# Splitting the index rows of a one-hot MLP kernel into a first group of 16 and the other 32

### Which function is being tuned?

```python
oh = jax.nn.one_hot(z, 48, dtype=float32).reshape(4096, 48 * 48)   # z: (4096, 48) int32
x = relu(bn1(oh @ w1.T + b1))                                      # w1: (512, 2304)
x = relu(bn2(x @ w2.T + b2))                                       # w2: (256, 512)
for i in range(2):
    r = x
    h = relu(bn(x @ rw1[i].T + rb1[i]))                            # 256 x 256
    h = bn(h @ rw2[i].T + rb2[i])
    x = relu(h + r)
return (x @ wout.T + bout).reshape(-1)
```

### What does the change do?

The index load is split: the first 16 rows are loaded ahead of w1, the other 32 behind the two halves of chunk 0. `z_exact` becomes two buffers, of 16 and of 32 rows; VectorE casts the first and POOL the second. POOL's iota for `pick_index` and its memset of `z_exact` are split in two each. TensorE spreads group 0 ahead of chunk 0, with two fills behind it, and groups 1 and 2 between chunks 0 and 1, behind a wait for POOL's cast. The fill behind the second half of chunk 0 is dropped.

```diff
--- before.py
+++ after.py
@@ -96,8 +96,9 @@
         table_probe = sb("table_probe", [1, 1])
 
 
-        z_rows = sb("z_rows", [N, TB], I32)
-        z_exact = sb("z_exact", [P, TB], BF16)
+        z_rows = sb("z_rows", [NG, TB], I32)
+        z_rest_rows = sb("z_rest_rows", [N - NG, TB], I32)
+        z_exact = sb("z_exact", [P, 2, TB], BF16)
 
 
         pick_index = sb("pick_index", [P, GROUPS, CG, NG], I32)
@@ -114,6 +115,8 @@
         odd_ps = [psum(f"odd_ps{m}") for m in range(M2)]
 
         z_in = sem("z_in")
+        z_rest_in = sem("z_rest_in")
+        z_rest_exact_ready = sem("z_rest_exact_ready")
         z_cleared = sem("z_cleared")
         z_exact_ready = sem("z_exact_ready")
         pick_index_set = sem("pick_index_set")
@@ -162,10 +165,12 @@
                 chunks = slice(W1_FIRST[i], W1_FIRST[i] + W1_LOADS[i])
                 sp.dma_start(w1_raw[:, chunks, :], w1_t[:, chunks, :]).then_inc(w1_in[i], 16)
 
-            sp.dma_start(z_rows[:, :], z_t).then_inc(z_in, 16)
+            sp.dma_start(z_rows[:, :], z_t[:NG, :]).then_inc(z_in, 16)
             for k in range(HALVED):
                 for h, cols in enumerate(HALVES):
                     sp.dma_start(w1_raw[:, k, cols], w1_t[:, k, cols]).then_inc(w1_half_in[k][h], 16)
+                if k == 0:
+                    sp.dma_start(z_rest_rows[:, :], z_t[NG:, :]).then_inc(z_rest_in, 16)
             for i in range(len(W1_LOADS)):
                 load_w1(i)
             sp.dma_start(vectors[:, :, :], bn_vectors).then_inc(vectors_in, 16)
@@ -185,10 +190,18 @@
             nc.gpsimd.iota(cat_index[:, :], [[P, CGROUPS]], base=0,
                            channel_multiplier=1).then_inc(cat_index_set, 1)
 
-            nc.gpsimd.iota(pick_index[:, :, :, :], [[NG, GROUPS], [0, CG], [1, NG]], base=0,
+            nc.gpsimd.iota(pick_index[:, 0, :, :], [[0, CG], [1, NG]], base=0,
                            channel_multiplier=-1).then_inc(pick_index_set, 1)
-
-            nc.gpsimd.memset(z_exact[:, :], 0.0).then_inc(z_cleared, 1)
+            nc.gpsimd.iota(pick_index[:, 1:, :, :], [[NG, GROUPS - 1], [0, CG], [1, NG]],
+                           base=0, channel_multiplier=-1).then_inc(pick_index_set, 1)
+
+            nc.gpsimd.memset(z_exact[:, 0, :], 0.0).then_inc(z_cleared, 1)
+            nc.gpsimd.memset(z_exact[:, 1, :], 0.0).then_inc(z_cleared, 1)
+
+            pool.wait_ge(z_rest_in, 16)
+            pool.wait_ge(z_cleared, 2)
+            nc.gpsimd.tensor_copy(z_exact[:N - NG, 1, :],
+                                  z_rest_rows[:, :]).then_inc(z_rest_exact_ready, 1)
 
         @block.tensor
         def _(pe):
@@ -197,6 +210,11 @@
                 return nc.tensor.matmul(fc1_ps[m][:, :], w[:, k, cols], onehot[:, k % SLOTS, :],
                                         start=first, stop=last)
 
+            def spread(g):
+                nc.tensor.matmul(z_ps[g][:, :], pick[:, g, :, :].rearrange("n c g -> n (c g)"),
+                                 z_exact[:, min(g, 1), :], start=True,
+                                 stop=True).then_inc(z_spread, 1)
+
             def fill(count):
                 for _ in range(count):
                     nc.tensor.matmul(odd_ps[1][:, :FILL], one_w, one_rows[:, :FILL],
@@ -213,7 +231,7 @@
                     for m in blocks:
                         last = fc1_product(m, k, w1_lo, False, False)
 
-                    if k == 0:
+                    if k == 0 and h == 0:
                         fill(1)
                 last.then_inc(onehot_used, 1)
 
@@ -259,11 +277,13 @@
                 nc.tensor.matmul(odd_ps[1][:, :], one_w, one_rows, start=True, stop=True)
             pe.wait_ge(pick_ready, 1)
             pe.wait_ge(z_exact_ready, 1)
-            for g in range(GROUPS):
-                nc.tensor.matmul(z_ps[g][:, :], pick[:, g, :, :].rearrange("n c g -> n (c g)"),
-                                 z_exact[:, :], start=True, stop=True).then_inc(z_spread, 1)
-            fill(1)
-            for k in range(HALVED):
+            spread(0)
+            fill(2)
+            fc1_halved_chunk(0)
+            pe.wait_ge(z_rest_exact_ready, 1)
+            for g in range(1, GROUPS):
+                spread(g)
+            for k in range(1, HALVED):
                 fc1_halved_chunk(k)
             for k in range(HALVED, TAIL_START):
                 fc1_chunk(k)
@@ -398,12 +418,12 @@
             dve.wait_ge(cat_step, 1)
             nc.vector.tensor_copy(cats[:, :], cat_shifted[:, :]).then_inc(cat_step, 1)
 
-            dve.wait_ge(pick_index_set, 1)
+            dve.wait_ge(pick_index_set, 2)
             nc.vector.tensor_scalar(pick[:, :, :, :], pick_index[:, :, :, :], 0, None,
                                     ALU.is_equal).then_inc(pick_ready, 1)
             dve.wait_ge(z_in, 16)
             dve.wait_ge(z_cleared, 1)
-            nc.vector.tensor_copy(z_exact[:N, :], z_rows[:, :]).then_inc(z_exact_ready, 1)
+            nc.vector.tensor_copy(z_exact[:NG, 0, :], z_rows[:, :]).then_inc(z_exact_ready, 1)
             dve.wait_ge(cat_step, 2)
             for k in range(HALVED):
                 make_onehot(k)
```

### What did one profiled run look like?

How to read it: one execution, slowest core, us unless ns; L and a number is a source line. 1 busy time by engine, 2 the same in 40 slices (tenths; PEclk the granted TensorE clock), 3 DMA queues, 4 the chain that set the end, 5 groups by cost and what they waited for, 6 DMA issues and landing times.

```text
span 63.5 us, 725 instructions; the slowest of 8 cores (63.2 to 63.7 us)
## 1 busy us (share of the span) xinstructions
PE 59.7 (94%) x260; PEld 46.7 (74%) x260; DVE 30.3 (48%) x60; ACT 26.5 (42%) x49; POOL 1.3 (2%) x7
## 2 busy tenths in 40 slices
PE   5967999999999999999999999999999999999960
PEld 1224788888888888888888888888888888888410
DVE  3339977799999999997800000000000145005500
ACT  5315333718668730001000666050455455664570
POOL 6200000000000000000000000000000000000000
PEclk9999999999999999999999999999999999999999
DMA  0779999999997994000000000000000000000000
GB/s 0 134 192 153 224 257 271 306 352 310 310 364 253 374 374 183 8 0 0 0 0 0 0 0 0 0 0 0 0 10 0 0 0 0 0 0 0 0 0 1
DMA packets 2089, 6.47 MB, mean 102 GB/s; under 512 B 500, under 2 KB 1014, under 8 KB 1958
## 3 DMA queue, kind: packets, MB, share of 16 engines
q1 hardware_dynamic: 2086, 6.43, 34.2%
HBM read 6.43 MB, written 0.00 MB: 101 GB/s over the span
## 4 chain that ended last, share of the span: by engine, by line
PE 89%; DMA 4%; DVE 2%; ACT 1%; issue 1%; DVEq 0%
PE fc_ps L197 52%; PE fc_ps L248 16%; PE even_ps L248 11%; PE odd_ps L248 5%; DMA z_rows<-z_t 4%; PE odd_ps L286 2%; PE fc_ps L286 1%; DVE onehot L355 1%; ACT y_row L343 1%; DVE z_exact L406 1%; PE even_ps L263 1%; PE odd_ps L202 0%; DVEq L351 0%
## 5 line engine op out<-in xcount | busy, mean ns | idle before, releaser
L197 PE MATMUL fc_ps<-onehot,w_hi 128*128 128x512 f32 x72 | 21.5, 396 | 0.4 <-DVE onehot L355 0.4
L197 PE MATMUL fc_ps<-onehot,w_lo 128*128 128x512 f32 x72 | 21.2, 392 | 0.0
L197 PEld LDWEIGHTS fc_ps<-onehot,w_hi 128*128 128x128 f32 x72 | 13.3, 188 | 3.5 <-DVE onehot L355 0.8
L197 PEld LDWEIGHTS fc_ps<-onehot,w_lo 128*128 128x128 f32 x72 | 13.5, 188 | 3.0
L363 DVE TENSOR_TENSOR w_lo<-w_raw,w_hi 128x512 fp32r<-128x512 f32 (+1 forms) x20 | 12.7, 635 | 1.4 <-ACT w_hi L308 1.3
L422 DVE SCALAR_TENSOR_TENSOR presum<-even_ps,bn_scale,x 128x256 f32<-128x256 f32 x4 | 1.8, 484 | 23.2 <-PE even_ps L248 23.2
L308 ACT ACTIVATE w_hi<-w_raw 128x512 fp32r<-128x512 f32 x16 | 9.1, 624 | 6.5 <-DMA w_raw<-w_t 6.5
L355 DVE TENSOR_SCALAR onehot<-even_ps,cats 128x512 fp32r<-128x512 f32 x12 | 9.0, 747 | 0.6 <-PE even_ps L263 0.6
L294 ACT ACTIVATE h<-fc_ps,bn_shift,bn_scale 128x512 f32<-128x512 f32 x4 | 3.1, 782 | 6.9 <-PE fc_ps L197 6.9
L336 ACT ACTIVATE x<-presum,bn_shift 128x256 f32<-128x256 f32 x8 | 3.8, 511 | 4.0 <-DVE presum L422 4.0
L355 DVE TENSOR_SCALAR onehot<-odd_ps,cats 128x512 fp32r<-128x512 f32 x6 | 4.5, 753 | 0.0
(11 more groups left out here) (45 smaller groups left out, 29.4 us busy)
## 6 DMA issues: line engine op xcount, KB each, us to landing
w_raw<-w_t SPq DMA_DIRECT2D x4, 768.0 KB, 12.3
dense_w<-dense_t SPq DMA_DIRECT2D x1, 1536.0 KB, 17.2
w_raw<-w_t SPq DMA_DIRECT2D x4, 128.0 KB, 3.8
w_raw<-w_t SPq DMA_DIRECT2D x2, 256.0 KB, 5.6
w_raw<-w_t SPq DMA_DIRECT2D x1, 512.0 KB, 7.5
z_rows<-z_t SPq DMA_DIRECT2D x1, 96.0 KB, 2.7
vectors<-bn_vectors SPq DMA_DIRECT2D x1, 35.0 KB, 14.4
y<-y_row SPq DMA_DIRECT2D x2, 1.0 KB
```

The source lines that it names most:

```text
L197: return nc.tensor.matmul(fc1_ps[m][:, :], w[:, k, cols], onehot[:, k % SLOTS, :], start=first, stop=last)
```

### How long did it take before?

| | |
|---|---|
| time, median of 3 runs | 65.95 us (65.82 to 66.14) |
| the profiled execution's own time | 65.67 us |
| its span on the slowest core | 63.7 us (cores 63.2 to 63.7) |
| PE busy | 59.7 us, 94% |
| DVE busy | 30.3 us, 48% |
| ACT busy | 26.5 us, 42% |
| POOL busy | 1.3 us, 2% |
| index load `z_rows` | 96 KB, 1 issue |
| w1 halves | 4 issues of 128 KB |

### What happened to the run time?

Slower: a run takes 2.6% more time than it did.

| | before | after |
|---|---|---|
| time, median of 6 runs | 65.91 us | 67.62 us |
| ratio, 95% interval | | 1.0265 (1.0223 to 1.0306) |
| the profiled execution's own time | 65.67 us | 67.65 us |
| its span on the slowest core | 63.7 us | 65.7 us |
| PE busy on that core | 60.8 us | 62.3 us |

The change makes the kernel 2.65% slower, 1.7 us. One of the six runs after took 74.36 us, with the cores of one die at a granted clock of 0.87 to 0.93, and the ratio leaves it out; the other five lie between 67.33 and 68.22 us. The slowest core before is core 2; the 59.7 us of PE in the table ahead of the change are those of core 1.

What follows compares the result with a forecast made beforehand. TensorE's waits for the first chunks of w1 were taken as the bound, so the starts of chunks 1 and 2 count. Terms -0.25, +0.43 and -0.12 summed to +0.06 us; forecast 66.0 us, between 65.75 and 66.5.

Steps and rivals of the forecast that it cites:

- the strongest way to be slower: Before chunk 0: PE idles about 0.4 us, its clock rises later, some products take 0.43 instead of 0.23 us; 66.5 us.
- Its 512 columns less: TensorE ahead of chunk 0: the prediction said PE has 512 columns less to do there and idles for about 0.4 us.
- The sum: Earlier weights -0.25, two spreads in front of chunk 1 +0.43, dropped fill -0.12: together +0.06 us.
- the two spreads behind chunk 0: Two spreads now in front of chunk 1, about 0.21 us each: +0.43 us together.
- The gain of 0.25 us: Chunk 0's second half of weights has 64 KB less ahead of it at about 242 GB/s: -0.25 us.
- The index rows: Shorter first index load: cast and first onehot start perhaps 0.2 us earlier, mostly lost because warm-up matmuls end at 3.50.
- POOL's cast: Rows at about 6.1 us, cast 0.9, ready at about 7, just before the spreads at about 7.2.
- the other way to be slower: Index rows or POOL's cast come late, at 7.8 instead of 7 us, giving 66.5 us.
- The cap on the gain: Chunk 2's first weight load has slack 0.12 us; bytes ahead are the same, its issue one DMA later, so gain is capped.

### Why was the prediction wrong?

The prediction was 66.0 us, between 65.75 and 66.5; measured were 67.62 us against 65.91 before.

**Main cause.** The change takes two of the three spreads, 1,024 columns, from in front of chunk 0 and puts only one more fill of 256 columns there. TensorE then has nothing to do for 0.49 us while VectorE makes the first onehot. On three of the eight cores TensorE's clock, read from the durations of its matmuls, then stayed at 1.2 GHz until 8.7 to 10 us; in the kernel before every core had risen to 2.4 GHz by about 6 us. On such a core chunk 0's eight products took 3.79 us instead of the 2.20 us of a core that rose in time, and chunk 1 started 2.14 us later. The slowest core sets the time. With three more fills in the gap and nothing else changed the kernel took 66.14 us (1.0029 of before, 1.0000 to 1.0059). With TensorE's new order alone, on the kernel before with its single load and cast, it took 67.58 us (1.0262). With the fill that was dropped behind chunk 0 put back, and the gap left, it took 67.86 us (1.0281). Whether the clock answers to the idle time or to the missing columns was not separated: here the one comes with the other.

**The step that failed** is the rank and the price of the clock. The prediction named this mechanism, fewer columns ahead of chunk 0, an idle time of about 0.4 us and some products at 0.43 instead of 0.23 us, but only as the strongest way to be slower. It left the clock out of its sum and priced it at 66.5 us, +0.5. The idle time was about right (0.49 us measured). Its 512 columns less are 768 by the change itself, two spreads gone and one fill more. The price was far too low: at 0.2 us each, +0.5 us is two or three products at the low level, where chunk 0's eight products, a fill, the two spreads and on core 1 a first part of chunk 1 ran there, for 2.14 us. Eight products and two spreads at 0.2 us each would have given 2.0 us, an estimate of about 67.9 us.

It also took no account of the number of cores. Which cores are slow differs from run to run, but in every run of the three kernels with the gap (the changed one, TensorE's new order alone, the dropped fill put back) at least one of the 8 cores has a span of 65.0 us or more, and one is enough; in their profiled executions it was 3, 4 and 6. With the gap filled no core is above 64.4 us, and in the kernel before none is above 64.2. So the fastest time with the gap, 67.33 us, lies above the slowest of the kernel before, 66.34.

**The sum** of the other terms, +0.06 us, is small beside this, and so is what the runs leave for it: the cores that rose in time have a median span of 63.3 us, against 63.5 for the eight cores before, and the kernel with the gap filled lies 0.25 us above before. Of its terms, the two spreads behind chunk 0 were right: 0.23 + 0.21 = 0.44 us on a core whose clock had risen (forecast 0.43). The gain of 0.25 us, from the second half of chunk 0's weights landing sooner, was not: it was read from core 2, where ScalarE begins that half at 6.03 us and TensorE's weight load waits 0.2 us for it. On the other seven cores before, ScalarE begins it at 4.62 to 5.33 us and TensorE does not wait for it. It came only 0.14 us sooner, at 4.89 instead of 5.03 us by the medians.

**The index rows.** The first cast was forecast 0.2 us earlier; it starts at 2.60 instead of 2.92 us, by the medians of the eight cores. That buys little, as was said: in the chain the first spread begins behind the warm-up, at 3.49 us. It does not make the gap either, which is there with the single load as well.

**POOL's cast** was put at 0.9 us and its end at about 7. It took 0.60 us on six cores and about 0.80 on two, began at 5.0 to 5.5 us instead of the forecast 6.1, and was done at 5.6 to 6.3 us. It delays nothing: the other way to be slower that was named, index rows and POOL's cast coming late, did not happen.

**The cap on the gain**, that chunk 2's weights arrive no sooner, was not put to the test, as there was no gain. ScalarE begins chunk 2 at 7.83 to 8.55 us (before: 8.00 to 8.74), so the loads behind the inserted one came no later.

### What carries over to other kernels?

A matmul that does useful work in the shadow of a wait also keeps TensorE busy while its clock is still low; whoever moves it away should put fill in its place, counted at the low level's 0.43 us per 512 columns. Here as many columns as before ahead of chunk 0 brought the ratio from 1.0265 to 1.0029; fewer were not tried. Price a late rise as (all matmuls up to the next rise) x (their time at 1.2 GHz less that at 2.4), and on several cores as if the slowest core gets it, as it did here in every run. Look for it in the mean time of the same matmul at the start of each core's trace, not in the clock column alone.

### What did the runs show of the hardware that was not expected?

- An idle time of 0.49 us ahead of the first rise of the clock delays that rise by several us on some cores. Without it the rise came at about 3.5 to 6 us before the change, and up to about 6.7 us in the kernel with the gap filled; with the gap it came by about 5 us or not before 8.7 us in all three kernels that have it. The gap does not always do this. In the changed kernel three of the eight cores had risen ahead of it, and idle time behind the rise cost them nothing of the clock (core 4 idled for 1.26 us). Of the five that entered it at the low level, cores 3 and 6 ran nearly all of chunk 0 at 2.4 GHz. Before the change core 4, idle for 0.25 us while at the low level, still rose by about 6 us, and core 1, idle for 0.57 us behind the warm-up, ran its first spread at 2.4 GHz at 4.07 us. How short a gap is harmless was not tried.
- The moment of the rise differs from core to core within one execution of one program. The Trainium skill, "TensorE: Matmul & The Clock Gate", Part 1, says that the number of matmuls at the low level varies between runs of one kernel with the phase of the clock gate at its start. That the rise came at 3.5 to 6 us on the eight cores before fits that; no run here shows the phase. The same place says that for modelling "the ramp penalty is <1% of a typical kernel span"; here the late rise alone cost core 1 2.14 us of a span of 65.7, 3.3%, and the measurement decides.
- The granted clock of the profile read 1.00 in the stretches in which 512 columns took 0.43 us. It does not show this low level at the start of the program; the durations do.
- POOL's cast of 32 x 512 int32 to bf16 took 0.60 us on six cores and about 0.80 on two; its two memsets of 128 x 512 bf16 took 0.55 and 0.73 us.
